# Routing weights and context mixing on GpSimd, early layer-norm deviations on ScalarE, batch 0's maxima by head range, filler matmuls in the prologue, and a new step table

### What is the reference?

```python
# attention: x is (4, 512, 128), ctx is (4, 77, 128)
q = layernorm(x) @ W_Q + b_Q ; k = ctx @ W_K + b_K ; v = ctx @ W_V + b_V
sim = q k^T / sqrt(8), per head; where(mask, finfo.min, sim)
x = x + tanh(g_xattn) * (softmax(sim) v @ W_O + b_O)
# mixture of experts
xf = layernorm(x) ; logits = xf @ Wr + expert_bias
top_v, top_i = top_k(logits, 2) ; rw = scatter(softmax(top_v), top_i)
h = silu(xf @ Wg[e]) * (xf @ Wu[e]) ; out = sum_e rw[:, e] * (h @ Wd[e])
out = out + (silu(xf @ Sg) * (xf @ Su)) @ Sd
x = x + tanh(g_ffn) * out
```

### Which lines change?

- GpSimd computes all of the routing weights (before: one power on GpSimd, eight steps on VectorE); the reciprocal becomes a power of -1.
- GpSimd makes the mixing matrices of batches 1 to 3 and the second half (AI[:, :, 1]) of all; VectorE makes only AI[:, 0, 0]. Batch 0's key context has a matmul of its own.
- The reciprocal deviations of the first layer norm of batches 0 and 1 are made on ScalarE as exp(-0.5 ln(var + eps)); before by a power on GpSimd.
- Batch 0's 12 maxima run head range by head range over the four tiles (before: tile by tile), and the first ones need only query groups 0 and 1. Batch 1's keys come after the eighth.
- TensorE runs filler matmuls (`spin`), whose results nobody reads, in the prologue.
- The feed-forward weights are prepared on GpSimd at steps 11 to 13 instead of in the prologue. Indicator copies 1 and 2 move to steps 2 and 8. Small loads move to other queues.
- Most entries of the step table and of MAX_RUN shift by 0 to 3 steps.

```diff
-MAX_RUN = [2, 2, 2, 2, 2, 1, 1]
+MAX_RUN = [3, 0, 2, 2, 3, 0, 2]
...
-    "mx": [None, 0, 9, 20], "split_max": [None, 6, 16, 26], "mt": [None, 7, 17, 27],
+    "mx": [None, 0, 10, 20],
+    "split_max": [None, 6, 16, 26],
+    "mt": [None, 7, 17, 28],
...
-    "x2h": [17, 27, 38, 49], "x2l": [18, 28, 39, 49], "logits": [19, 29, 41, 50], "sum": [19, 30, 41, 49], "first_pick": [20, 31, 44, 49], "pick": [22, 32, 45, 50],
-    "weights": [24, 34, 46, 52], "rt": [27, 35, 48, 54],
+    "x2h": [17, 27, 40, 49],
+    "x2l": [19, 27, 39, 49],
+    "logits": [19, 29, 41, 50],
+    "sum": [19, 32, 43, 50],
+    "first_pick": [19, 32, 44, 50],
+    "pick": [19, 32, 45, 51],
+    "rt": [27, 35, 48, 54],
+    "ind": [None, 2, 8],
...
+FFN_WEIGHTS = [11, 12, 13]
+K1_AT = 7
+def max_unit(b, n):
+    return (n % NT, n // NT) if b == 0 else (n // len(MAXJ), n % len(MAXJ))
...
 # GpSimd
-            pool.wait_ge(var1_ready, 1)
-            rstd(MV1, VE1, RS1, 0, rs1_ready)
...
+            pool.wait_ge(prep, PREP_RV)
+            step(pool.tensor_tensor(AI[:, :, 1], ID[0:LK, 0:LK].unsqueeze(1).to_broadcast([LK, B, LK]), VE[:].unsqueeze(2).to_broadcast([LK, B, LK]), ALU.mult))
+            def mixing(b):
+                step(pool.tensor_scalar(AI[:, b, 0], ID[0:LK, 0:LK], VC[:, b:b + 1], None, ALU.mult))
+                step(pool.tensor_scalar(SPREAD[:, b], INV[:, b], RV[:, b:b + 1], None, ALU.mult))
+                pool.tensor_tensor(AI[:, b, 0], AI[:, b, 0], SPREAD[:, b], ALU.add).then_inc(mix_ready, 1)
+            for b in range(1, B):
+                mixing(b)
...
+            def routing_weights(b):
+                pool.wait_ge(dm_ready, b + 1)
+                step(pool.tensor_tensor(EX[:, b], EULER[:], DM[:, b], ALU.pow))
+                step(pool.tensor_scalar(SM[:, b], EX[:, b], 1.0, None, ALU.add))
+                step(pool.tensor_tensor(W1[:, b], SM[:, b], MINUS[:], ALU.pow))
+                step(pool.tensor_tensor(W2[:, b], EX[:, b], W1[:, b], ALU.mult))
+                step(pool.tensor_tensor(RA[:, b], OH[:, b, 0], over_experts(W1[:, b]), ALU.mult))
+                step(pool.tensor_tensor(RB[:, b], OH[:, b, 1], over_experts(W2[:, b]), ALU.mult))
+                step(pool.tensor_tensor(RW[:, b], RA[:, b], RB[:, b], ALU.add))
+                step(pool.tensor_copy(RHL[:, b, :, 0:E], RW[:, b]))
+                pool.tensor_tensor(RHL[:, b, :, E:2 * E], RW[:, b], RHL[:, b, :, 0:E].bitcast(F32), ALU.subtract).then_inc(rhl_ready, 1)
...
 # ScalarE
+            def first_rstd(b):
+                act.wait_ge(var1_ready, b + 1)
+                act.activation(VE1[:, b], MV1[:, b, :, 1], ACT.Ln, bias=SMALL[:]).then_inc(ls_ready, 1)
+                act.wait_ge(ls_ready, b + 1)
+                act.activation(RS1[:, b], VE1[:, b], ACT.Exp, scale=-0.5).then_inc(rs1_ready, 1)
...
             xnt(0)
-            first_context(0)
+            first_context()
             act.wait_ge(d_bq, 48)
             first_queries(0)
+            first_rstd(1)
             first_queries(1)
+            kx(0)
             first_queries(2)
             first_queries(3)
-            kx(0)
+            context(0)
...
-            indicator(2)
+            xnt(1)
+            act.wait_ge(prep, PREP_MI)
+            indicator(0)
...
+            qh(1)
+            context(1)
+            kx(1)
...
 # VectorE
-            first_queries(0)
-            ln1_apply(1)
             v.wait_ge(d_bk, 48)
             keys_k(0)
-            for g in range(1, G):
-                first_queries(g)
-            keys_k(1)
+            first_queries(0)
+            first_queries(1)
             for n in range(3 * NT):
                 maximum(0, n)
+                if n == 0:
+                    ln1_apply(1)
                 if n == 1:
+                    first_queries(2)
+                if n == 3:
+                    first_queries(3)
+                if n == 8:
                     ql(1)
+                if n == K1_AT:
+                    keys_k(1)
...
 # TensorE
+            def spin(bank, times):
+                for _ in range(times):
+                    pe.matmul(bank[:, 0:P], ID[:], ID[:], start=True, stop=True)
...
             pe.wait_ge(const_ready, CONST_ID)
+            spin(acc[1], 17)
             t1(0)
...
+            first_context()
+            spin(sring[1], 2)
+            pe.wait_ge(wqx_ready, 2)
             pe.wait_ge(xnt_ready, 1)
             first_queries(0)
             keys_k(0)
+            for g in range(1, G):
+                first_queries(g)
+            pe.wait_ge(mix_ready, 1)
+            context(0)
+            spin(dring[2], 4)
+            pe.wait_ge(kx_ready, HG)
+            for n in range(3 * NT):
+                if n % NT == 0:
+                    pe.wait_ge(q0l_ready, n // NT + 2)
+                if n in (1, 2, 3, 5, 9, 10, 11):
+                    spin(sring[1], 3)
+                if n == 4:
+                    t1(1)
+                if n == 6:
+                    q(1)
+                if n == 7:
+                    pe.wait_ge(mix_ready, B - 1)
+                    pe.wait_ge(prep, PREP_SEL)
+                    context(1)
+                maximum(0, n)
+                if n == K1_AT:
+                    keys_k(1)
+            spin(sring[1], 2)
+            max_rows(0)
+            spin(sring[1], 3)
```

### What does the profiler show before the change?

The page is one execution under the profiler, slowest core; times in us unless marked ns, Lnnn a source line. Parts: engine busy times, 40 slices in busy tenths (PEclk is TensorE's granted clock), DMA queues, the critical chain, the costliest instruction groups (busy, mean ns, idle before and its releaser), DMA issues.

```text
span 169.9 us, 2316 instructions
## 1 busy us (share of the span) xinstructions
PE 144.7 (85%) x714; PEld 105.8 (62%) x714; DVE 129.5 (76%) x364; ACT 77.9 (46%) x131; POOL 41.3 (24%) x63
## 2 busy tenths in 40 slices
PE   0079976499998999879896899999899989999993
PEld 0055744386765667446562556578688869888892
DVE  4895999399697769946999569439998996995651
ACT  3124789713579473883618574761212122222120
POOL 7619871526502000500313041200002200200000
PEclk9999995559999999999999999999999999999999
DMA  4890214100042003300000000000000010010011
GB/s 116 239 214 2 32 46 108 31 0 4 22 101 64 0 4 93 93 0 2 2 0 4 0 0 0 0 0 0 4 2 0 0 64 4 0 62 0 0 66 62
DMA packets 7723, 6.11 MB, mean 36 GB/s; under 512 B 3787, under 2 KB 5631, under 8 KB 7711
## 3 DMA queue, kind: packets, MB, share of 16 engines
q1 hardware_dynamic: 6991, 5.69, 12.8%
q0 software_dynamic: 288, 0.14, 0.5%
q10 hardware_dynamic: 432, 0.13, 0.3%
HBM read 2.55 MB, written 1.05 MB: 21 GB/s over the span
## 4 chain that ended last, share of the span: by engine, by line
PE 62%; DVE 18%; ACT 12%; issue 4%; DMA 2%; POOL 1%; DVEq 0%; ACTq 0%
PE acc L1031 16%; PE dring L1070 6%; PE sring L1070 6%; PE sring L1014 5%; PE dring L1113 4%; PE dring L996 3%; DVE MX L674 3%; PE dring L984 3%; PE acc L1113 3%; ACT KX L507 3%; ACT KX L496 2%; DVE RD L713 2%; DVE AR L862 2%; PE acc L1088 2%; PE post L1042 2%
## 5 line engine op out<-in xcount | busy, mean ns | idle before, releaser
L1031 PE MATMUL acc<-PROB,VBD 128*128 128x512 f32 (+1 forms) x80 | 41.4, 599 | 0.0
L1014 PE MATMUL sring<-QX,KX 128*128 128x512 f32 (+1 forms) x48 | 33.5, 725 | 2.2 <-ACT QX L558 2.2
L515 ACT ACTIVATE PROB<-sring 128x512 f32<-128x512 f32 (+1 forms) x40 | 23.5, 595 | 20.7 <-PE sring L1014 20.5
L674 DVE TENSOR_REDUCE MX<-dring 128x6 f32<-128x462 f32 (+1 forms) x48 | 25.8, 578 | 7.2 <-PE dring L996 6.9
L568 ACT ACTIVATE XNT<-sring 128x512 f32<-128x512 f32 x20 | 12.0, 600 | 37.8 <-PE sring L1070 37.8
L996 PEld LDWEIGHTS dring<-KX,QX 96*128 96x128 f32 x80 | 15.0, 219 | 9.7 <-issue 4.2
L996 PE MATMUL dring<-KX,QX 96*128 96x308 f32 (+1 forms) x80 | 18.3, 341 | 2.0 <-DVE MX L674 0.9
L1014 PEld LDWEIGHTS sring<-QX,KX 128*128 128x128 f32 (+1 forms) x48 | 9.3, 197 | 13.1 <-issue 8.2
L445 POOL TENSOR_TENSOR EX<-EULER,DM 128x4 f32<-128x4 f32 x4 | 4.0, 1008 | 50.3 <-DVE DM L767 50.3
L862 DVE TENSOR_TENSOR AR<-XNT,acc 128x512 f32<-128x512 f32 x16 | 11.0, 686 | 5.0 <-PE acc L1088 4.8
L1031 PEld LDWEIGHTS acc<-PROB,VBD 128*128 128x128 f32 (+1 forms) x80 | 12.9, 191 | 2.4 <-issue 1.2
(11 more groups left out here) (165 smaller groups left out, 292.2 us busy)
## 6 DMA issues: line engine op xcount, KB each, us to landing
QX<-QH SPq DMA_DIRECT2D x24, 64.0 KB, 2.0
X<-in_x SPq DMA_DIRECT2D x4, 256.0 KB, 4.5
QX<-QL SPq DMA_DIRECT2D x12, 64.0 KB, 2.0
out<-XN SPq DMA_DIRECT2D x3, 256.0 KB, 2.0
WGU<-in_L_ffn_Wg SPq DMA_DIRECT2D x1, 256.0 KB, 5.6
WGU<-in_L_ffn_Wu SPq DMA_DIRECT2D x1, 256.0 KB, 5.6
WD<-in_L_ffn_Wd SPq DMA_DIRECT2D x1, 256.0 KB, 3.0
out<-XN SPq DMA_DIRECT2D x2, 128.0 KB, 1.8
```

What stands on the lines that cost most here:

```text
L515: act.activation(PROB[0:rows, n % PR], sring[n % 2][0:rows, :], ACT.Exp, scale=DH ** -0.5).then_inc(exp_ready, 1)
L674: v.tensor_reduce(MX[:, b, n // 3, h0:h1], bank[:, 0:(h1 - h0) * LK].rearrange("p (h k) -> p h k", k=LK), AX.X, ALU.max).then_inc(drained, 1)
L1014: last = pe.matmul(sring[n % 2][0:rows, :], KX[:, b % QB, at:at + rows], QX[:, b % QB, g], start=(k == 0), stop=(k == len(parts) - 1))
L1031: last = pe.matmul(acc[(2 * b + half) % 2][:], VBD[0:rows, b % QB, c, half], PROB[0:rows, n % PR], start=(c == 0), stop=(c == NC - 1))
```

### How long did it take before?

| | us |
|---|---|
| time, median of 3 runs | 171.77 (171.75 to 173.47) |
| profiled execution, its time | 171.78 |
| its span in the profile | 169.9 |
| PE (TensorE) busy | 144.7 (85%) |
| DVE (VectorE) busy | 129.5 (76%) |
| ACT (ScalarE) busy | 77.9 (46%) |
| POOL (GpSimd) busy | 41.3 (24%) |

### Faster or slower?

Run time went down by 3.1%.

The changed kernel took 167.08 us (median of 4 runs, 167.04 to 168.27) against 171.82 us (171.75 to 173.47): a ratio of 0.9688, 95% interval 0.9643 to 0.9734. The forecast was 164.3 us with a range of 160.8 to 168.0. So the sign and the range held, and the sum was 2.8 us too hopeful. Some executions of a kernel take over 1.5% longer than its fastest; the ratios leave these out, and the lowest run stands beside each median.

The account below looks back on a forecast made before the run. The prediction took VectorE to bound the kernel up to the first scores matmul at 32.66 us and TensorE from 34 us on. Its terms gave 171.8 - 3.5 - 2.5 - 1.5 = 164.3 us, range 160.8 to 168.0.

Parts of the forecast that it names:

- Step 1: Before the first scores matmul: batch 0's maxima end near 26 us and scores begin near 29, gaining 3.5 us.
- Step 2: Matmul work from 34 to 38 us: spin matmuls keep the granted clock up, halving its time, gaining 2.5 us.
- Step 3: Main loop: routing weights leave VectorE, 6 us in all, but TensorE limits most of it, gaining 1.5 us.
- The rival of the prediction: Last batches' routing rows late from GpSimd, TensorE stalling 3 us on two batches, spins not paying: about 174 us; chance 0.03.

### Why was the prediction right in sign and range, and too hopeful in its sum?

**The main cause.** Most of the 4.7 us were gained in the main loop, by the new step table together with the routing weights' move to GpSimd. Put alone into the kernel before, these two brought 3.5 us by medians (168.49 us against 172.0) and 3.9 by lowest runs (167.74 against 171.69). Everything else that the change does, the new prologue with its fillers and the work moved out of it, brought 1.5 us when put in alone (lowest run 170.06 us against 171.55). Table and weights need each other. By lowest runs, the kernel with the new prologue alone took 170.06 us; with the weights moved as well 169.61, a gain of 0.45; with the new table instead 169.07, a gain of 1.0; with both 167.04, a gain of 3.0. In the profile 2.3 us of it are TensorE's idle time between 80 and 100 us, 3.0 us before and 0.7 after.

**Step 1, the prologue, was put at 3.5 us; the first scores came 1.5 us earlier.** The forecast had the last of batch 0's maxima end near 26 us and scores begin near 29; they came at 28.68 and 31.17. The step counted the work that leaves VectorE as time. VectorE did lose 2.1 us of work between 10 and 30 us (17.25 to 15.14), but it then waited 1.48 us for the key product, 1.24 for the first scores of a maximum, and 1.19 for one behind the second context products. Work that had stood ahead of the maxima (a layer norm's application, two query groups, one key split, 4.4 us) now stands between them. What was read rightly is ScalarE: moving the two indicator copies let the row copies begin at 29.65 instead of 31.48, and this is nearly the whole of the 1.5 us.

**Step 2, the clock, was put at 2.5 us; in the stretch it named it is worth about 0.3.** With the full clock throughout, the kernel with only the prologue changed took 10.9 us from its first exponential to its fifth. The kernel before, at half clock for most of that, took 11.2. The prediction took TensorE, busy 3.95 of 4 us at half clock, for the limit; but VectorE was busy 3.76 of the same 4, and at full clock the steps wait for VectorE and GpSimd (layer norm of batch 2, with a power of 1.05 us between two VectorE pieces). The fillers as a whole are worth more than that, since without them the kernel took 168.26 us, 1.2 more; where these arise stays open. Steps 1 and 2 together were put at 6.0 us, and the new prologue alone, which had the full clock, brought 1.5 in all.

**In the profiled execution more was lost to the clock later.** There the changed kernel ran at half clock for 6.8 us between 60 and 80 us, where the kernel before kept 1.00. From the 20th to the 25th exponential it took 10.8 us (73.1 to 83.9), and the kernel with the main loop's changes alone, which issues the same matmuls there at full clock, 7.6 (75.6 to 83.1): 3.3 us, about half of 6.8, with TensorE never idle in either. The kernel with batch 0's picks moved later, whose mean of 0.88 from 66 to 80 us stands for 3.4 us at half clock, took 9.1 (73.3 to 82.4), 1.6 more. This is the price within that stretch and not of the kernel: three other executions of the changed kernel took 167.04 us at a mean clock of 0.990 and 167.10 and 167.07 at 0.969. By these means the latter two had some 7 us more at half clock (an estimate, twice the difference of the means times 165.3 us of span) and were no more than 0.1 us longer. They were not profiled, so where their half clock fell is not known. TensorE stood idle some 1.8 us around the first logits in all three profiled kernels, so this idleness alone does not decide the fall. The Trainium skill, "TensorE: Matmul & The Clock Gate", section "What's actually happening", names two levels, 1.2 and 2.4 GHz, chosen by how busy the engine has been. The rows agree on the two levels: stretches that lie wholly in one show 0.50 or 1.00.

**Step 3, the main loop, was put at 1.5 us; it brought 3.5 to 3.9.** This term was undersized. The prediction read VectorE's 6 us of routing weights against TensorE's idle time and took little of it as winnable. It saw the right number, 3.0 us idle from 80 to 100, and asked only how much VectorE is relieved, not what stands ahead of what. With the old table on the new prologue TensorE was idle 3.0 us from 80 to 95 with the weights on VectorE and 3.1 with them on GpSimd. Batch 1's residual stood behind a maximum that TensorE had yet to compute: input ready at 85.45 us, VectorE idle 1.55 us, start at 87.51. With only the spread of the maxima put back the kernel took 168.22 us, 1.1 more, with the same idle 1.55 us; with only batch 0's picks moved back by one and three steps, 168.02, 0.9 more, since six small steps of a pick then stand ahead of the normalisation that the projection waits for (it starts 1.75 us after its input, not 0.94). What the other entries of the table hold was not tried.

**The rival of the prediction, a late GpSimd and fillers that do not pay (174 us), did not come, but a late GpSimd exists.** Nine steps on GpSimd take 4.3 us, as forecast (4). With the second pick three steps later they held up the next reciprocal deviations, queued behind them, by 0.4 us (87.28 to 87.67). The table that came with the change starts them 5.3 us earlier, out of the way. The fillers paid, by 1.0 to 1.2 us.

So the first two terms together were too large by 4.5 us, and the third was too small by 2.0 to 2.4. The two parts, measured alone, add up to 5.0 to 5.4 us, more than the 4.7 they bring together. That the sum stayed inside the range rests on errors of opposite sign and is luck in part.

### What carries over to other kernels?

When work moves to another engine, ask at once what is queued behind it there and behind it here: an in-order queue turns unneeded early work into a wait for needed work, and the move pays only with a schedule that fits it. Look for rows where an engine is idle ahead of an instruction whose successor already had its input; such a wait is gained by order alone. And work taken off a busy engine is a gain only up to the next arrival of its inputs: write down when each input comes before counting the sum.

### What did the runs show of the hardware?

- Where TensorE had no idle time, a half-clock stretch made the work it fell on longer by about half the stretch's length (6.8 us by 3.3, 3.4 us by 1.6). Where TensorE was not the limit it cost nearly nothing (0.3 us in the first attention steps). In profiled executions it came at different places in kernels that differ only in a few table entries, and in that of the prologue alone not at all. What it costs a whole execution is not settled by these: the changed kernel took 167.04 us at a mean clock of 0.990 and 167.07 at 0.969.
- GpSimd and VectorE can disturb each other. A cast on VectorE (SELE) took 0.41 us before and 1.51 us after; now a clear of KX on GpSimd runs from 2.56 to 3.94 us beside it, and the cast ends at 4.22. Before, the same clear ran beside the first layer norm's application, which took 1.88 us for four pieces (one of them 1.30), against 1.12 us now. All profiled kernels agree: the cast takes 0.41 us in the two with the old prologue and 1.50 or 1.51 in the seven with the new one. The Trainium skill, "SBUF — State Buffer", section "SBUF: two separate sides", describes an exclusive lock on a port pair that VectorE's two-port modes share with GpSimd, the later one being blocked until the first is done. The cast's end just after the clear's agrees with it; that the cast runs in such a mode no run here shows.
- Powers on GpSimd cost 1.01 to 1.06 us for 128x4 values in the changed kernel, where an addition of the same size costs 0.23. On ScalarE the logarithm and the exponential that replace one took 0.30 and 0.20 us.
